# Opening of the third phase: first image's modes emptied by two engines, low parts ahead of the weights, first y banks interleaved

**Trace summary.** The page is one execution under the profiler, slowest core; times in us unless marked ns, Lnnn a source line. Parts: engine busy times, 40 slices in busy tenths (PEclk is TensorE's granted clock), DMA queues, the critical chain, the costliest instruction groups (busy, mean ns, idle before and its releaser), DMA issues.

```text
span 2872.2 us, 78866 instructions
## 1 busy us (share of the span) xinstructions
PE 2576.3 (90%) x32683; PEld 2204.6 (77%) x32683; DVE 2431.6 (85%) x3694; ACT 1651.9 (58%) x2171; POOL 1107.6 (39%) x903
## 2 busy tenths in 40 slices
PE   4899988444449999999999999999999999999999
PEld 1433334244448999999999999999999999999998
DVE  4777767433338999999999999999999999999998
ACT  3666677111135666756666675666667566666654
POOL 2333443111104444444444444444444444444444
PEclk9999999767869999999999999999999999999999
DMA  9999999999956566765766676575657657665664
GB/s 238 290 299 296 295 295 271 259 303 310 302 96 133 139 135 140 156 145 123 169 137 137 138 158 144 123 169 136 138 136 160 142 125 168 136 140 128 139 148 111
DMA packets 1138529, 517.84 MB, mean 180 GB/s; under 512 B 540053, under 2 KB 1129877, under 8 KB 1136149
## 3 DMA queue, kind: packets, MB, share of 16 engines
q1 hardware_dynamic: 1095092, 437.54, 65.3%
q10 hardware_dynamic: 36480, 50.33, 6.5%
q0 software_dynamic: 6624, 25.17, 2.7%
HBM read 361.99 MB, written 150.99 MB: 179 GB/s over the span
## 4 chain that ended last, share of the span: by engine, by line
issue 36%; POOL 26%; PE 8%; DVE 2%; POOLq 0%; DVEq 0%; ACT 0%; ACTq 0%
POOL b_vb L1226 16%; POOL b_m L1234 10%; PE ps L860 6%; PE ps L834 1%; PE ps L828 1%; DVE b_zl L1157 0%; PE ps L808 0%; POOLq L1224 0%; DVE b_vb L1152 0%; DVE b_ob L1176 0%; DVE b_ob L1171 0%; DVE b_th L1141 0%; DVE b_ob L1172 0%; DVE b_vb L1153 0%; DVE b_wl L1116 0%
## 5 line engine op out<-in xcount | busy, mean ns | idle before, releaser
L1226 POOL TENSOR_TENSOR b_vb<-b_yb 128x512 f32<-128x512 f32 x512 | 529.1, 1054 | 1104.7 <-ACT b_yb L968 1104.7
L1157 DVE SCALAR_TENSOR_TENSOR b_zl<-b_vb,b_sc,b_zh 128x1024 f16<-128x1024 f32 x512 | 655.5, 1314 | 23.8 <-ACT b_zh L978 20.5
L860 PE MATMUL ps<-b_wh,b_zh 128*128 128x192 f16 (+2 forms) x6080 | 622.8, 239 | 6.6 <-DVE b_zl L1157 5.8
L860 PE MATMUL ps<-b_wl,b_zh 128*128 128x192 f16 (+2 forms) x6080 | 619.0, 238 | 0.0
L860 PE MATMUL ps<-b_wh,b_zl 128*128 128x192 f16 (+2 forms) x6080 | 619.0, 238 | 0.0
L978 ACT ACTIVATE b_zh<-b_vb,b_sc 128x1024 f16<-128x1024 f32 x512 | 586.7, 1162 | 45.3 <-DVE b_vb L1153 28.2
L968 ACT ACTIVATE b_yb<-ps 128x512 f32<-128x512 f32 x512 | 306.1, 599 | 501.4 <-PE ps L834 495.3
L860 PEld LDWEIGHTS ps<-b_wh,b_zh 128*128 128x128 f16 x6080 | 493.1, 98 | 63.9 <-issue 18.8
L860 PEld LDWEIGHTS ps<-b_wl,b_zh 128*128 128x128 f16 x6080 | 495.5, 98 | 23.4
L860 PEld LDWEIGHTS ps<-b_wh,b_zl 128*128 128x128 f16 x6080 | 495.4, 98 | 23.4
L1176 DVE SCALAR_TENSOR_TENSOR b_ob<-ps,b_sc,b_ob 128x512 f32<-128x512 f32 x512 | 383.1, 748 | 27.0 <-DVE b_ob L1172 0.5
(11 more groups left out here) (150 smaller groups left out, 3083.9 us busy)
## 6 DMA issues: line engine op xcount, KB each, us to landing
room<-x SPq DMA_DIRECT2D x256, 512.0 KB, 7.2
b_xt<-x SPq DMA_DIRECT2D x256, 512.0 KB, 7.4
out<-b_ob SPq DMA_DIRECT2D x256, 512.0 KB
modes_x<-a_xc POOLq DMA_DIRECT2D x8, 1024.0 KB, 7.4
room<-L_conv_w_pos_r SPq DMA_DIRECT2D x2, 4096.0 KB, 33.7
room<-L_conv_w_pos_i ACTq DMA_DIRECT2D x2, 4096.0 KB, 38.5
m_w<-L_conv_w_pos_r SPq DMA_DIRECT2D x2, 4096.0 KB, 37.5
m_w<-L_conv_w_pos_i ACTq DMA_DIRECT2D x2, 4096.0 KB, 42.3
```

The source lines that it names most:

```text
L860: last = nc.tensor.matmul(ps[:, CV + i, (row + q0) * C:(row + q1) * C], z[:, pair % RING, part, :], w[:, part, q0:q1, :].rearrange("p q o ...
L1157: v.scalar_tensor_tensor(z_slot(zl, g), v_slot(g), of("rstd", g // NY), z_slot(zh, g), ALU.mult, ALU.subtract).then_inc(z_lo, 1)
L1226: nc.gpsimd.tensor_tensor(vb[:, g % 4, :, 0:2, :], cols[:, :, :, 0:PH], cols[:, :, :, 1:1 + PH], ALU.subtract)\
```

**Starting point.**

| | before |
|---|---|
| median of 3 runs | 2875.8 us (2875.06 to 2875.96) |
| the profiled execution: time / span | 2873.91 / 2872.2 us |
| mean granted clock of TensorE | 0.966 |
| TensorE busy | 2576.3 us (90%) |
| VectorE busy | 2431.6 us (85%) |
| ScalarE busy | 1651.9 us (58%) |
| GpSimd busy | 1107.6 us (39%) |
| first work of phase B | 816.69 us from the span's start |
| first mode bank turned (start) | 823.73 us |
| first transform bank (start) | 840.11 us |
| first y bank (start) | 857.16 us |
| first convolution product (start) | 870.44 us |

**Computes.**

```python
def _L0_conv_ref(u, w_pos_r, w_pos_i, w_neg_r, w_neg_i):
    ...
    u_ft = jnp.fft.rfft2(u, axes=(1, 2))
    w_pos = jax.lax.complex(w_pos_r, w_pos_i)
    w_neg = jax.lax.complex(w_neg_r, w_neg_i)
    top = _compl_mul2d(u_ft[:, :M1, :M2, :], w_pos)
    bot = _compl_mul2d(u_ft[:, h - M1:, :M2, :], w_neg)
    ...
    return jnp.fft.irfft2(out_ft, s=(h, w), axes=(1, 2)).astype(u.dtype)
...
x = x + _L0_conv_ref(_gn(x), L0_conv_w_pos_r, L0_conv_w_pos_i, L0_conv_w_neg_r, L0_conv_w_neg_i)
x = x + _L1_conv_ref(_gn(x), L1_conv_kernels, 0)
```

**Patch.** For image 0 alone the second half of each mode bank's copies goes from ScalarE to VectorE; ScalarE squares the bank when both have signalled. VectorE takes each bank's product right behind its copy. The high parts of the transform come ahead of `high_weights` on ScalarE; the low parts come ahead of `weights` on VectorE, and `centre` stands behind the first y bank's sums. For the first three y banks, ScalarE copies bank g + 1 ahead of rounding bank g, and VectorE makes the sums of bank g + 1 ahead of the low part of bank g.

```diff
--- before.py
+++ after.py
@@ -699,7 +699,7 @@
         eh = con("eh").rearrange("p (f h) -> p f h", f=2)
         om_in, xm_in = sem("om_in"), sem("xm_in")
         x_in = [sem(f"bx_in{u}") for u in range(XU)]
-        oc_turned, oc_evac = sem("oc_turned"), sem("oc_evac")
+        oc_turned, oc_evac, oc_first = sem("oc_turned"), sem("oc_evac"), sem("oc_first")
         squares_done, part_ready, group_done, var_ready, sd_ready = map(sem, ("squares_done", "part_ready", "group_done", "b_var_ready", "sd_ready"))
         sig_done, fro_ready, froot_ready = map(sem, ("sig_done", "fro_ready", "froot_ready"))
         mean_ready, mrow_done, om_fixed, next_ready = map(sem, ("mean_ready", "mrow_done", "om_fixed", "next_ready"))
@@ -918,11 +918,14 @@
                 bank = ps[:, S0 + q % 2, :].rearrange("p (y f k) -> p f k y", y=4, f=2)
                 for f in range(2):
                     last = nc.scalar.activation(oc[C * f:C * f + C, :, 8 * q:8 * q + 8:2], bank[0:C, f, :, :], ACT.Copy)
-                for f in range(2):
-                    last = nc.scalar.activation(oc[C * f:C * f + C, :, 8 * q + 1:8 * q + 8:2], bank[C:P, f, :, :], ACT.Copy)
+                if bn > 0:
+                    for f in range(2):
+                        last = nc.scalar.activation(oc[C * f:C * f + C, :, 8 * q + 1:8 * q + 8:2], bank[C:P, f, :, :], ACT.Copy)
                 last.then_inc(oc_evac, 1)
 
                 act.wait_ge(oc_evac, bn * NOT + (q + 1))
+                if bn == 0:
+                    act.wait_ge(oc_first, q + 1)
                 acc = terms[:, bn % 2, q:q + 1]
                 if q == 0:
                     rest = ps[0:C, S0, P:]
@@ -990,12 +993,14 @@
                 take_modes(0, q)
             root_sd(0)
             root_fro(0)
-            high_weights(0)
             for q in range(NHB):
                 t_high(0, 0, q)
+            high_weights(0)
             act.wait_ge(cleared, 1)
+            take_y(0)
             for g in range(NF):
-                take_y(g)
+                if g + 1 < NF:
+                    take_y(g + 1)
                 high(g, 0)
             for k in range(NBLK):
                 b = k // NB
@@ -1028,6 +1033,15 @@
 
 
 
+            def take_first_modes(q):
+
+                dve.wait_ge(oc_turned, q + 1)
+                bank = ps[:, S0 + q % 2, :].rearrange("p (y f k) -> p f k y", y=4, f=2)
+                for f in range(2):
+                    last = v.tensor_copy(oc[C * f:C * f + C, :, 8 * q + 1:8 * q + 8:2], bank[C:P, f, :, :])
+                last.then_inc(oc_first, 1)
+                dve.wait_ge(oc_first, q + 1)
+
             def cross(q):
 
                 def piece(bn, step):
@@ -1185,12 +1199,19 @@
             v.memset(yb[:, :, :, 0:1], 0.0)
             v.memset(yb[:, :, :, 1 + W:], 0.0).then_inc(cleared, 1)
             step = Chain(dve, bstep, 0, STEPS)
-            for piece in pieces:
+            for q in range(NOT):
+                take_first_modes(q)
+                pieces[q](0, step)
+            for piece in pieces[NOT:-2]:
                 piece(0, step)
             for q in range(NHB):
                 t_low(0, 0, q)
+            weights(0, step)
+            sums(0)
+            centre(0, step)
             for g in range(NF):
-                sums(g)
+                if g + 1 < NF:
+                    sums(g + 1)
                 low(g)
             for k in range(NBLK):
                 b, kb = divmod(k, NB)
```

**Effect.** The edit hardly moved the run time (-0.27%).

The changed kernel takes 2867.07 us (median of 10 runs, 2864.91 to 2869.1) against 2874.89 us for the kernel before (10 runs, 2872.68 to 2876.68): ratio 0.9973, 95% interval 0.9965 to 0.9982. That is 7.8 us or 0.27% less; the interval runs from 0.18% to 0.35% less, so it is clear of no change, but its weak end lies just inside 0.2%. The profiled execution took 2868.24 us, with a span of 2866.5 us.

The account below looks back on a forecast made before the run. TensorE was taken as the bound after the opening, so an earlier first product brings the end forward equally. Modes 2.9, transform 3.1 and y banks 2.9 sum to 8.9 us, plus 0.4 for clock: 2866.5 us, 2863 to 2870 in 8 of 10.

Parts of the forecast that it names:

- Modes: Four mode banks: ScalarE's second pair of copies, 0.77 us, goes to VectorE; 0.72 us saved a bank, 2.9 us in all.
- Transform: Transform stretch: VectorE's low parts start behind the first transform bank, about 3.1 us sooner, and keep their own rate.
- Y banks: First y bank to first product: about 10.4 us, 2.9 us less, although the 1.2 us centre stands in VectorE's path.
- Clock: First block's products: fewer gaps may raise TensorE's clock earlier, worth up to 2.4 us; 0.4 us added.
- The way to a slower time: New spacing leaves TensorE at low clock some three blocks more, about 4.9 us each: 2881 us; slower given 0.02.

**Why the prediction held, and where its sum was off.**

The kernel took 2867.07 us where 2866.5 was forecast. The main cause of the measured outcome: the third phase opened with a serial chain on which TensorE waited, and the first convolution product now comes 6.52 us sooner after the first mode bank (40.19 us instead of 46.71); 1.17 us more came in the first blocks, and the loop behind them, in which TensorE is busy 1974 of 1985 us, did not change its length (1984.98 and 1984.89 us), so the end moved by 7.8 us. Each part shortens the chain by itself: in the traces the time from the first mode bank to the end fell by 2.8 us with only the mode copies divided between ScalarE and VectorE, by 3.1 us with only the transform ahead of the weights, and by 5.4 us with only the y banks in a pipeline. These don't add up to 7.8, for two reasons. Of the last two savings, 1.0 and 2.3 us lie in the first blocks, where TensorE's clock rose earlier and where the full change won only 1.2; and the full change lost 1.1 us in the y banks to a piece of VectorE's work, the centre, that the kernel with only the pipeline doesn't have between its y banks.

**Modes, 2.9 us forecast, 2.76 measured.** The step was that ScalarE loses one 0.77 us pair of copies in each of four banks. The copies ran side by side from the same bank, 0.80 us on ScalarE, near its 0.77 before, and 0.87 on VectorE. This step held.

**Transform, 3.1 us forecast, 1.85 measured.** The step was that the low parts can start behind the first transform bank and then keep their rate. This is the term that was mis-sized most. The forecast leaves 2.5 us between the start of the first bank and the low parts (5.61 less 3.1); that has room for a bank at 1.2 us, the mean of the eight (9.60 us), and for ScalarE's 1.2 us. But the first banks are made at the low level of TensorE's clock (granted 0.50, which is 1.2 GHz of 2.4). The first bank reached ScalarE after 2.00 us, the low parts started after 3.23 us, and the next two banks came at 1.7 us, slower than VectorE's 1.4 us for a bank. So 0.7 us were lost at the start and 0.59 in two waits. Before the change this slow head was hidden, since ScalarE and VectorE were at the weights. With only the transform put ahead of the weights the stretch was 14.97 us, so it was not the modes that took the rest.

**Y banks, 2.9 us forecast, 1.91 measured.** The step was that the product comes 10.4 us after the first y bank, with the centre priced at 1.2 us in VectorE's path. The centre is VectorE's work on the centre taps of the convolution's weights: two casts and two subtractions, which the change puts between the sums of the first and of the second y bank. Its price failed: it took 2.35 us (857.96 to 860.31), as it now ran beside GpSimd's differences, and the second bank's sums started 5.71 us after the first y bank, where with no centre between them they start after 4.32. With GpSimd held until the centre was made, and nothing else changed, the two subtractions took 0.59 us and not 1.46, the second bank's sums started 0.88 us sooner and the stretch was 10.52 us and not 11.37. This shows the collision as the cause of 0.85 us. That figure, with a centre of 1.5 us, is also what shows the pipeline itself to be priced about rightly. With the centre moved ahead of the first bank's sums, where VectorE stands idle for 1.18 us, the stretch was 9.93 us, though 0.36 us of that came from a second y bank that TensorE's clock brought earlier; with the y banks alone in a pipeline, and no centre between them, it was 10.29 us.

The Trainium skill has the mechanism, in "SBUF — State Buffer", section "Who interferes with whom": a VectorE instruction with two inputs in SBUF contends with a GpSimd instruction that reads SBUF, and the one that comes second waits. The traces agree: the subtractions, with two inputs in SBUF, took 1.46 us beside GpSimd and 0.59 us without it, and the loss was all in the second of the two, which started 0.03 us behind GpSimd's operation and took 1158 ns where the first took 284; while the sums, which have one input in PSUM, stayed at 0.41 to 0.42 us in both.

**Clock, 0.4 us forecast, 1.17 measured.** The step was that fewer gaps may let TensorE's clock rise earlier in the first block. Before, six groups of products in the first block ran at the low clock (0.99 us a group in the timeline), after it three; a group costs 0.39 to 0.40 us more there, which is the 1.17 us. The direction was right and the size a guess. It is also not a property of the change that one trace can prove: the same stretch took 14.44 us with only the y banks in a pipeline, 15.91 us with the centre moved first, where TensorE had a 1.62 us gap just ahead of the product, and 14.45 us with GpSimd held, where it had a gap of 1.61 us. Why the clock fell in one of the last two and not in the other stays open.

The forecast gain was 9.3 us and the measured one 7.8. Modes, transform and y banks were forecast 0.1, 1.25 and 1.0 us too large and the clock 0.8 us too small, so two errors of a microsecond were in part paid for by the guess on the clock. That the time itself came within 0.6 us is luck in part too: the forecast stood on 2875.8 us for the kernel before, which in ten runs took 2874.89 us, 0.9 us less. The way to a slower time, the low clock for three blocks more, did not occur: the clock was at full level from the first block's second half in every trace.

**What to carry to other kernels.**

Where the loop behind an opening is bound by one engine, an opening's wait is worth its full length at the end, and it is best measured between starts in the trace: here the spans of two traces differed by 2 us ahead of any change. Price a pipeline's first items by their own rows and not by the mean of all: a slow head that some other work used to hide becomes the new wait. And when a small piece of work is moved, look for the idle gap it fits into, and for which engine works beside it there: the same centre cost nothing in one gap and over a microsecond 1.8 us later. When single parts are measured alone, compare them stretch by stretch: their totals here sum to 11.3 us and the whole gave 7.8, as the parts share what the clock can give back.

**What the runs showed of the hardware that wasn't expected.**

- Two subtractions of 64x128 on VectorE took 0.59 us alone and 1.46 us beside one 1.04 us operation of GpSimd: the loss, 0.87 us, is most of GpSimd's operation and lies wholly in the subtraction that started second (1158 ns). Holding GpSimd alone took the loss away.
- The pair of casts went from 0.46 to 0.73 us, and the low part of the first y bank from 1.28 to 1.76 us, in traces where GpSimd worked beside them. No run isolates these two.
- The reverse is seen when VectorE is first: in the kernel before, GpSimd's differences, 1.04 us alone, took 1.66 us when they started (862.70) 0.5 us into a 1.28 us low part (862.17). This isn't isolated either.
- ScalarE and VectorE copied two halves of one PSUM bank at the same time at 0.80 and 0.87 us a pair; ScalarE alone had taken 0.77 us for its pair.
